# Hadamard feed-forward: first cross-block step moved to TensorE, GpSimd out of the half-tile units, ScalarE rounding all rows

**Trace summary.** The page is one execution under the profiler, slowest core; times in us unless marked ns, Lnnn a source line. Parts: engine busy times, 40 slices in busy tenths (PEclk is TensorE's granted clock), DMA queues, the critical chain, the costliest instruction groups (busy, mean ns, idle before and its releaser), DMA issues. The chain is left out here.

```text
span 2108.5 us, 30129 instructions
## 1 busy us (share of the span) xinstructions
PE 1843.8 (87%) x10644; PEld 1284.0 (61%) x10644; DVE 1233.1 (58%) x2706; ACT 828.4 (39%) x1739; POOL 235.7 (11%) x270
## 2 busy tenths in 40 slices
PE   5899999989989998995678874589899899898999
PEld 3566647856865884783345552457657567476776
DVE  4443466547647654655767776876475565654443
ACT  2222263335326325333666664543243243432222
POOL 1111130002003002002100002700000000000221
PEclk9999999999999999997899996899999999998999
DMA  5300010000000000002010003020000000000000
GB/s 233 141 1 1 1 72 1 1 11 1 1 2 10 1 1 11 1 1 90 32 40 12 2 2 150 1 117 1 1 10 0 10 0 0 10 0 0 1 1 20
DMA packets 12498, 52.12 MB, mean 25 GB/s; under 512 B 1888, under 2 KB 3168, under 8 KB 9824
## 3 DMA queue, kind: packets, MB, share of 16 engines
q1 hardware_dynamic: 12384, 50.54, 6.3%
HBM read 49.49 MB, written 1.05 MB: 24 GB/s over the span
## 5 line engine op out<-in xcount | busy, mean ns | idle before, releaser
L676 ACT ACTIVATE l1x_shared<-l1x_ps_s,l1x_small 128x640 f32<-128x640 f32 (+1 forms) x128 | 120.0, 938 | 282.2 <-DVE l1x_small L523 282.2
L521 DVE TENSOR_REDUCE l1x_small<-l1x_ps_s 128x1 f32<-128x640 f32 (+1 forms) x128 | 114.0, 891 | 113.0 <-PE l1x_ps_s L733 113.0
L754 PE MATMUL l1x_ps_o<-l1x_v,l1x_shared 128*128 128x128 f32 x1408 | 178.5, 275 | 1.6 <-DVE l1x_shared L538 1.6
L676 ACT ACTIVATE l3x_shared<-l3x_masked,l3x_small 128x512 f32<-128x512 f32 x128 | 92.4, 722 | 200.9 <-DVE l3x_small L528 200.9
L754 PEld LDWEIGHTS l1x_ps_o<-l1x_v,l1x_shared 128*128 128x128 f32 x1408 | 167.3, 192 | 2.3 <-DVE l1x_shared L538 2.3
L754 PE MATMUL l3x_ps_o<-l3x_v,l3x_shared 128*128 128x128 f32 x1024 | 137.1, 277 | 3.2 <-DVE l3x_shared L538 3.2
L528 DVE CUSTOM_DVE_ANT_0 l3x_masked<-l3x_ps_s,weights 128x512 f32<-128x512 f32 x128 | 88.2, 691 | 83.5 <-PE l3x_ps_s L730 83.5
L730 PE MATMUL l1x_ps_s<-l1x_kT,l1x_qT 128*128 128x512 f32 x256 | 133.3, 603 | 0.0
L730 PE MATMUL l3x_ps_s<-l3x_kT,l3x_qT 128*128 128x512 f32 x256 | 132.6, 600 | 0.0
L754 PEld LDWEIGHTS l3x_ps_o<-l3x_v,l3x_shared 128*128 128x128 f32 x1024 | 125.2, 193 | 3.9 <-DVE l3x_shared L538 3.9
L1112 PE MATMUL l0f_ps_u<-weights,l0f_xnT 128*128 128x512 f32 (+1 forms) x320 | 126.4, 538 | 0.0
(11 more groups left out here) (410 smaller groups left out, 3680.1 us busy)
## 6 DMA issues: line engine op xcount, KB each, us to landing
weights<-in_ctxT SPq DMA_DIRECT2D x12, 512.0 KB, 4.1
weights<-in_l0f_d SPq DMA_DIRECT2D x1, 2176.0 KB, 22.9
weights<-in_l0f_g SPq DMA_DIRECT2D x1, 2112.0 KB, 15.6
weights<-in_l0f_u SPq DMA_DIRECT2D x1, 2112.0 KB, 19.9
l0x_ctxT<-in_ctxT SPq DMA_DIRECT2D x4, 512.0 KB, 9.7
l0x_ctx<-in_ctx SPq DMA_DIRECT2D x4, 512.0 KB, 10.4
weights<-in_l1x_wq SPq DMA_DIRECT2D x1, 2048.0 KB, 11.2
weights<-in_l1x_wo SPq DMA_DIRECT2D x1, 2048.0 KB, 15.6
```

The costliest lines, as they stand in the source:

```text
L521: c = link(nc.vector.tensor_reduce(negmax[:, u:u + 1], ps_s[:, u % 2, 0:keys(j)], AX_X, ALU.max, negate=True))
L676: nc.scalar.activation(probs[:, u % 2, 0:keys(j)], src, ACT.Exp, bias=negmax[:, u:u + 1], scale=query_rs(u) if rope else -1.0, accum_out=r ...
L754: last = nc.tensor.matmul(ps_o[:, h, :], probsT[:, u % 2, k, :], v[:, k, g * HD:(g + 1) * HD], start=(k == 0), stop=(k == n - 1))
```

**Starting point.**

- time, median of 3 runs: 2107.38 us (2107.01 to 2107.59)
- the profiled execution's own time: 2110.24 us
- its span: 2108.5 us
- mean granted TensorE clock: 0.954
- busy in the span: TensorE matmul, VectorE, ScalarE, GpSimd: 1843.8, 1233.1, 828.4, 235.7 us
- `l1f`: first instruction, last row's sum into the residual: 974.81, 1043.5 us
- `l2f`: first instruction, last row's sum into the residual: 1285.48, 1387.0 us

**Reference program.**

```python
def fwht(x):                       # over the last dimension, n = 1024
    h = 1
    while h < n:
        x = x.reshape(-1, n // (2 * h), 2, h)
        a, b = (x[..., 0, :], x[..., 1, :])
        x = jnp.stack([a + b, a - b], axis=-2).reshape(-1, n)
        h *= 2
    return x * (1.0 / np.sqrt(n))

def bitlinear(x, w):
    return einsum('bsh,oh->bso', act_quant(x), weight_quant(w))

def h_bitlinear(x, w):
    return einsum('bsh,oh->bso', act_quant(fwht(x)), weight_quant(w))
...
    # l2f: y = h_bitlinear(silu(bitlinear(x, w_gate)) * bitlinear(x, w_up), w_down)
```

**Modification.**

- The matrix that the transform multiplies with becomes two matrices of 128 x 256, [H, H] and [H, -H]. Two accumulating matmuls give the sum and the difference of a pair of blocks, so that PSUM holds the pairs.
- ScalarE copies only the second pair (256 columns) to SBUF. VectorE makes both halves of the fours from it and the first pair in PSUM. The transform's PSUM buffer is given back by VectorE (`fours_ready`) instead of by ScalarE (`had_taken`).
- GpSimd keeps only the weight rounding of up and down. The rounding of x and of all transformed rows is ScalarE's, in both ternary feed-forwards.

```diff
-            def add_fours(n):
+            def make_fours(n):
                 t, f = n // 2, n % 2
-                dve.wait_ge(pairs_ready, 2 * (n + 1))
+                dve.wait_ge(second_taken, n + 1)
                 if t >= 2:
                     dve.wait_ge(h_turned, 2 * (t - 1))
-                nc.vector.tensor_tensor(fours[:, t % 2, f * HF:f * HF + 2 * P], pairs[:, n % 2, 0:2 * P], pairs[:, n % 2, 2 * P:4 * P],
-                                        ALU.add).then_inc(four_added, 1)
+                for half, op in enumerate((ALU.add, ALU.subtract)):
+                    at = f * HF + half * 2 * P
+                    nc.vector.tensor_tensor(fours[:, t % 2, at:at + 2 * P], ps_e[:, 2 + n % 2, 0:2 * P], second[:, n % 2], op).then_inc(fours_ready, 1)
...
+            if hadamard:
+                for i, sign in enumerate((1.0, 1.0, 1.0, -1.0)):
+                    nc.vector.tensor_scalar(signed[:, i // 2, i % 2], had, sign, None, ALU.mult).then_inc(signed_ready, 1)
...
                     if 5 <= s < N + 5:
-                        add_fours(s - 5)
+                        make_fours(s - 5)
...
             pool.wait_ge(scale_ready, 1)
             near_one(1, up_clipped)
-            pool.wait_ge(sx_ready, 1)
-            for t in range(T):
-                nc.gpsimd.tensor_scalar(xn[:, t, :], xn[:, t, :], row["sx"][:, t:t + 1], ROUND, ALU.mult, ALU.add).then_inc(x_rounded, 1)
             near_one(2, down_clipped)
-            if hadamard:
-                for n in range(N + 1):
-                    if n < N:
-                        pool.wait_ge(had_taken, n + 1)
...
-                        nc.gpsimd.tensor_tensor(out[:, :, 0, :], two[:, :, 0, :], two[:, :, 1, :], ALU.add).then_inc(pairs_ready, 1)
-                        nc.gpsimd.tensor_tensor(out[:, :, 1, :], two[:, :, 0, :], two[:, :, 1, :], ALU.subtract).then_inc(pairs_ready, 1)
...
-            pool.wait_ge(sy_ready, 1)
-            for t in range(1, T, 2):
...
-                nc.gpsimd.tensor_scalar(rounded[:, t % 2], hh[:, t], row["sy"][:, t:t + 1], ROUND, ALU.mult, ALU.add).then_inc(h_rounded, 1)
...
-            def take_had(n):
+            def take_second(n):
                 act.wait_ge(had_psum, n + 1)
                 if n >= 2:
-                    act.wait_ge(pairs_ready, 2 * (n - 1))
-                nc.scalar.copy(blocks[:, n % 2], ps_e[:, 2 + n % 2]).then_inc(had_taken, 1)
-
-            def round_even(t):
+                    act.wait_ge(fours_ready, 2 * (n - 1))
+                nc.scalar.copy(second[:, n % 2], ps_e[:, 2 + n % 2, 2 * P:4 * P]).then_inc(second_taken, 1)
+
+            def round_rows(t):
                 if t >= 2:
                     act.wait_ge(hq_ready, t - 1)
-                    act.wait_ge(h_rounded, t)
                 nc.scalar.activation(rounded[:, t % 2], hh[:, t], ACT.Identity, bias=round_at[:, 0:1],
                                      scale=row["sy"][:, t:t + 1]).then_inc(h_rounded, 1)
...
+            act.wait_ge(sx_ready, 1)
+            for t in range(T):
+                nc.scalar.activation(xn[:, t, :], xn[:, t, :], ACT.Identity, bias=round_at[:, 0:1],
+                                     scale=row["sx"][:, t:t + 1]).then_inc(x_rounded, 1)
...
-            for s in range(0, T + 2, 2):
+            for s in range(T + 1):
                 if s < T:
-                    round_even(s)
-                if s >= 2:
+                    round_rows(s)
+                if s >= 2 and s % 2 == 0:
                     take_odd(s - 1)
...
             def transform(n):
                 pe.wait_ge(hT_ready, n + 1)
                 if n >= 2:
-                    pe.wait_ge(had_taken, n - 1)
-                for k in range(FC // 2):
-                    last = nc.tensor.matmul(ps_e[:, 2 + n % 2, k * P:(k + 1) * P], hT[:, n % 2, k * P:(k + 1) * P], had[:], start=True, stop=True)
+                    pe.wait_ge(fours_ready, 2 * (n - 1))
+                for pair in range(2):
+                    for k in range(2):
+                        at = (2 * pair + k) * P
+                        last = nc.tensor.matmul(ps_e[:, 2 + n % 2, pair * 2 * P:(pair + 1) * 2 * P], hT[:, n % 2, at:at + P],
+                                                signed[:, k].rearrange("p n d -> p (n d)"), start=(k == 0), stop=(k == 1))
                 last.then_inc(had_psum, 1)
```

More of the change, by code:

```diff
@@ L1204, in ternary_feed_forward @@
             hT = sb("hT", [P, 2, HF])
-            blocks = sb("blocks", [P, 2, HF])
-            pairs = sb("pairs", [P, 2, HF])
+            second = sb("second", [P, 2, HF // 2])
+            signed = sb("signed", [P, 2, 2, P])
             fours = sb("fours", [P, 2, FF])
@@ L1222, in ternary_feed_forward @@
         (xn_ready, sx_ready, x_rounded, xq_ready, xqT_psum, xqT_ready, rows_ready, product_ready, gated_ready, h_ready, square_ready,
-         hT_psum, hT_ready, had_psum, had_taken, pairs_ready, four_added, four_subtracted, h_turned, k_var, k_log, k_ready, sy_ready,
+         hT_psum, hT_ready, had_psum, second_taken, fours_ready, signed_ready, h_turned, k_var, k_log, k_ready, sy_ready,
          h_rounded, hq_ready, hqT_psum, hqT_even, hqT_odd, y_ready, y_added) = (
@@ L1226, in ternary_feed_forward @@
                 "xn_ready", "sx_ready", "x_rounded", "xq_ready", "xqT_psum", "xqT_ready", "rows_ready", "product_ready", "gated_ready",
-                "h_ready", "square_ready", "hT_psum", "hT_ready", "had_psum", "had_taken", "pairs_ready", "four_added",
-                "four_subtracted", "h_turned", "k_var", "k_log", "k_ready", "sy_ready", "h_rounded", "hq_ready", "hqT_psum",
+                "h_ready", "square_ready", "hT_psum", "hT_ready", "had_psum", "second_taken", "fours_ready", "signed_ready", "h_turned", "k_var", "k_log", "k_ready", "sy_ready", "h_rounded", "hq_ready", "hqT_psum",
                 "hqT_even", "hqT_odd", "y_ready", "y_added"))
@@ L1258, in largest @@
                 link(nc.vector.tensor_reduce(row["hmax"][:, t:t + 1], hh[:, t], AX_X, ALU.max, apply_absolute_value=True))
-            def add_fours(n):
+            def make_fours(n):
                 t, f = n // 2, n % 2
-                dve.wait_ge(pairs_ready, 2 * (n + 1))
+                dve.wait_ge(second_taken, n + 1)
                 if t >= 2:
                     dve.wait_ge(h_turned, 2 * (t - 1))
-                nc.vector.tensor_tensor(fours[:, t % 2, f * HF:f * HF + 2 * P], pairs[:, n % 2, 0:2 * P], pairs[:, n % 2, 2 * P:4 * P],
-                                        ALU.add).then_inc(four_added, 1)
+                for half, op in enumerate((ALU.add, ALU.subtract)):
+                    at = f * HF + half * 2 * P
+                    nc.vector.tensor_tensor(fours[:, t % 2, at:at + 2 * P], ps_e[:, 2 + n % 2, 0:2 * P], second[:, n % 2], op).then_inc(fours_ready, 1)
             def add_halves(t):
-                dve.wait_ge(four_added, 2 * (t + 1))
-                dve.wait_ge(four_subtracted, 2 * (t + 1))
+                dve.wait_ge(fours_ready, 4 * (t + 1))
                 a, b = fours[:, t % 2, 0:HF], fours[:, t % 2, HF:FF]
@@ L1390, in _ @@
             near_one(1, up_clipped)
-            pool.wait_ge(sx_ready, 1)
-            for t in range(T):
-                nc.gpsimd.tensor_scalar(xn[:, t, :], xn[:, t, :], row["sx"][:, t:t + 1], ROUND, ALU.mult, ALU.add).then_inc(x_rounded, 1)
             near_one(2, down_clipped)
-            if hadamard:
-                for n in range(N + 1):
-                    if n < N:
-                        pool.wait_ge(had_taken, n + 1)
[L1399 to L1403, removed]
-                        nc.gpsimd.tensor_tensor(out[:, :, 0, :], two[:, :, 0, :], two[:, :, 1, :], ALU.add).then_inc(pairs_ready, 1)
-                        nc.gpsimd.tensor_tensor(out[:, :, 1, :], two[:, :, 0, :], two[:, :, 1, :], ALU.subtract).then_inc(pairs_ready, 1)
[L1406 to L1412, removed]
-            pool.wait_ge(sy_ready, 1)
-            for t in range(1, T, 2):
-                if t >= 2:
-                    pool.wait_ge(hq_ready, t - 1)
-                pool.wait_ge(h_rounded, t)
-                nc.gpsimd.tensor_scalar(rounded[:, t % 2], hh[:, t], row["sy"][:, t:t + 1], ROUND, ALU.mult, ALU.add).then_inc(h_rounded, 1)
         @block.scalar
@@ L1485, in _ @@
                     if 4 <= s < N + 4:
-                        take_had(s - 4)
+                        take_second(s - 4)
                 elif s >= 2 and s % 2 == 0:
@@ L1566, in _ @@
             pe.wait_ge(up_ready, 1)
+            if hadamard:
+                pe.wait_ge(signed_ready, 4)
             for s in range(N + (4 if hadamard else 0)):
```

**After the run.** The edit cost 1.2% of the run time.

| | before | after |
|---|---|---|
| time, median | 2107.49 us (2107.01 to 2110.34) | 2134.11 us (2132.15 to 2136.41) |
| ratio, 95% interval | | 1.0124 (1.0106 to 1.0141) |
| span of the profiled execution | 2108.5 us | 2131.6 us |
| busy: TensorE matmul, VectorE, ScalarE, GpSimd | 1843.8, 1233.1, 828.4, 235.7 us | 1859.3, 1234.4, 841.0, 170.8 us |

What follows compares the result with a forecast made beforehand. TensorE was taken to bound the Hadamard loop first, later VectorE and GpSimd; after the change, a serial chain. Plus 21.5 us in that span and minus 3.2 us outside it gave 2125.5 us, range 2118 to 2131.

Steps and rivals of the forecast that it cites:

- the chain: Hadamard unit loop: products, SiLU, gating, fours and transform run serially, 5.1 us a step instead of 2.19.
- eleven steps: Hadamard unit loop, steps 5 to 15 at 5.1 us each: 56 us.
- the first two wide transforms: Hadamard unit loop: the first two transforms of doubled width add 1.7 us.
- what follows the eleven steps: End of the Hadamard loop: VectorE finishes three tiles and the row scales, 12.4 us.
- the width of the matmuls: Hadamard transform: streams 256 instead of 128 columns, eight float32 matmuls taking 1.75 us.
- the rival without the wait: Hadamard loop: wait does not bind, steps cost TensorE's 3.04 us, kernel about 2103 us; faster was given 0.04.
- the terms outside the loop: Both feed-forwards, start and end: rounding by ScalarE saves 0.3 us and some 1.3 us in each, together 3.2 us.
- The step that failed at the start: Start of both feed-forwards: ScalarE rounding x saves 1.3 us, GpSimd's earlier weight work takes most back, 0.3 us net each.
- The step that failed at the end: End of both feed-forwards: rounding by ScalarE alone, 1.24 us a row, saves some 1.3 us each.

Runs made afterwards that it cites:

- the rounding part alone: Kernel before, with rounding of x and all transformed rows moved to ScalarE, GpSimd going straight on to the down weights: 2112.24 us, ratio 1.0005.

**Why the kernel got slower, and where the prediction was right and wrong.**

**The cause.** The kernel takes 1.0124 times as long because TensorE's Hadamard transform now waits for work that stands behind a result of the same step. In step s TensorE issues the products of unit s and then the transform of unit s-3. The change lets that transform start only when VectorE has made the fours of unit s-5, and VectorE's program makes them in its step s, after the gating of unit s, which needs SiLU and, before that, the products of step s. Since both engines work in order, the step is the sum of the links: 5.09 us, where it had been 2.19 us early in the loop and 2.65 us on average over ten steps. TensorE stands idle for 1.82 us of each. With the copy of the second pair and the fours one step earlier, and nothing else altered, the wait was gone, the step was 3.03 us, the row scales came 20.3 of the added 21.8 us earlier and the kernel took 1.0020 times the time of before. Those 20.3 us are the number that shows the cause.

**Right: the direction, the chain and its length.** The forecast found this chain in the program's order and priced it at 5.1 us a step from durations of the trace before; it measured 5.09, with small misses that cancel (products to SiLU 1.28 us where 1.17 were reckoned, the transform 1.62 where 1.75). It put the row scales of the Hadamard feed-forward 21.2 us later, 21.5 from the loop less 0.3 at the start; they came 21.8 us later. Term by term: eleven steps 55.9 us (56 forecast), the first two wide transforms 1.6 (1.7), what follows the eleven steps 13.0 (12.4).

**Right: the width of the matmuls is a smaller matter.** Doubling the columns was to add 0.86 us to the chain. With the columns halved again and the wait kept the step fell to 4.25 us, by 0.84, and the two feed-forwards still took 11.2 us more than before.

**Half right: the rival without the wait.** If the wait did not bind, a step was to cost TensorE's 3.04 us and the kernel was to take about 2103 us, less than before. With the release one step earlier the step was 3.03 us, but the kernel took 1.0020 times the time of before (1.0008 to 1.0032), so without the wait, too, the change gained nothing here.

**Wrong: the terms outside the loop.** The forecast took off 3.2 us for them: 0.3 us at the start of each feed-forward and 1.3 us at the end of each. Measured, the first products came 1.36 and 1.56 us later, and the ends, from the scales to the last residual sum, gained 0.11 us (17.88 to 17.77) in the feed-forward without the transform and 0.86 us (18.65 to 17.79) in the Hadamard one. Over both feed-forwards the kernel lost 21.5 us where 18.3 were forecast. Of these 3.2 us, 2.1 lie in the feed-forward without the transform (0.5 us longer, where 1.6 less were forecast), 0.4 in the end of the Hadamard one and 0.6 ahead of its row scales.

- The step that failed at the start was the price of an overlap. Rounding x on ScalarE was to save 1.3 us, "most of which GpSimd's earlier weight work [...] takes back": noticed, and priced at 1.0 us. It cost 3.2 us: the normalisation of x went from 5.96 to 9.19 us in the Hadamard feed-forward and from 4.33 to 7.56 us in the other. With GpSimd's rounding of the down weights held back until all of x was clipped, the first products of both started 3.2 us earlier (20.11 and 19.67 us) and the two feed-forwards took 6.65 us less. So the move of x's rounding to ScalarE was worth more than the 1.3 us forecast, 1.9 and 1.7 us at the first products, and the overlap lost nearly twice that. Starting the down weights at the scales of x changed nothing (first products at 23.39 and 22.74 us), since the overlap only moved to VectorE's work on the gate weights, 1.23 us each alone and 2.75 and 2.79 us beside GpSimd. Part of the late start was made up by luck, through something that the forecast had no term for: TensorE's granted clock rose from 0.5 to 1.0 26.5 us after the start of the Hadamard feed-forward and not 30.0, and with the rounding part alone the sixth products came only 0.06 us later than before.
- The step that failed at the end was the assumption that the alternation of ScalarE and GpSimd set the pace of the rows in both feed-forwards. It did so only for the first rows; in the later ones VectorE, which clips, copies, sums and takes the moments, works almost without a gap before and after: four successive late clips of the Hadamard feed-forward began within 5.2 us before (1378.23 to 1383.44 us) and 5.4 us after (1397.94 to 1403.30 us). With the rounding part alone the Hadamard feed-forward's end did gain the forecast 1.33 us, the other's again only 0.11; why the changed kernel keeps less of it isn't shown.
- The rounding part alone, put on the kernel before, changed nothing that can be measured in the kernel's time (1.0005, 0.9992 to 1.0017). Its losses and gains cancel: in the traces the two feed-forwards together took 0.8 us less than before.

**Wrong: the range.** 2134.1 us lies 8.6 us above the forecast of 2125.5 us and 3.1 us above the range's upper end. Of the 8.6 us the terms just named are 3.2, and 0.3 is rounding in the forecast's own sum (2107.5 and 18.3 make 2125.8). The other 5.1 us (the measured 26.6 less 21.5) lie outside the two feed-forwards, for which the forecast had no term and no room. Either miss alone would have left the time inside the range of 2118 to 2131 us. The unchanged sublayers together took 1938.3 us in the trace before and 1939.9 us after, so 1.6 of the 5.1 us show in a trace; over all eight traced kernels this part ranged from 1938.3 to 1943.9 us with the same code. The remaining 3.5 us separate the profiled executions from the medians: the one of before took 2110.24 us, 2.75 above the median of 2107.49, that of after 2133.34, 0.8 below its own. The 2107.49 us are themselves a low draw: 34 later runs of the kernel before took 2107.83 to 2116.61 us, with medians of 2111.38 and 2112.47 us in two groups. Against these the changed kernel's 2134.11 us would be 22 to 23 us more, about what the two feed-forwards lost; but it wasn't run beside them. A kernel that was, the one with the down weights started at the scales of x, took as long in the two feed-forwards (191.9 us against 191.7) and 25.1 us more than the kernel before by the medians. So whether any of the 5.1 us belongs to the change stays open.

**What to carry to other kernels.**

When a buffer's release moves from one engine to another, write down for each engine what stands ahead of the release in its own step, and follow it back; if it reaches the waiting engine's work of the same step, the pipeline has become a loop and the step is the sum of its links. Making the release one step earlier took no further work or buffer here and was worth 1% of the kernel. A range should also have room for the code that nobody touches: here it took 1938.3 to 1943.9 us in eight traces. And when work is taken off GpSimd, look at what GpSimd does next: work that starts earlier can land on VectorE's path, and the place for it is a stretch in which VectorE waits anyway.

**What the runs showed of the hardware.**

**One VectorE operation stands still for the whole of a GpSimd operation.** The eight normalising operations of the Hadamard feed-forward took, from the tile's view of the kernel before and of the kernel after (duration ns min/median/max):

```profile
L1314 DVE TENSOR_SCALAR l2f_xn<-resid,moments,l2f_small x8: 383/402/2069, 1290.5 to 1296.0; 128x256 f32<-128x256 f32 x8
```

```profile
L1316 DVE TENSOR_SCALAR l2f_xn<-resid,moments,l2f_small x8: 384/1192/2070, 1289.4 to 1298.1; 128x256 f32<-128x256 f32 x8
```

One of them alone is 0.38 to 0.40 us; beside GpSimd the longest is 2.07 us, about as long as GpSimd's operation of 2.04 us. With two GpSimd operations in the stretch two of the eight are long, 2.07 and 2.06 us; with four GpSimd operations four are, 2.07, 2.05, 1.98 and 2.06 us, and the others still take 0.38 to 0.40. Two more GpSimd operations, 4.0 us of work, cost VectorE 3.2 us. The Trainium skill, SBUF — State Buffer, section SBUF: two separate sides, says that the port pair that GpSimd shares with VectorE, for the VectorE operations that need it, is "an exclusive lock, not a bandwidth split", held for a whole instruction. These rows agree: one held-up operation for each GpSimd operation, not eight slightly slower ones.

**It goes both ways, and depends on the operation.** The sum of the halves, both inputs in SBUF, took 1154 ns on average (at most 1.24 us) in the kernel before and 682 ns with GpSimd out of the loop; GpSimd's difference of the fours took 0.73 us beside VectorE's gating and 1.18 us beside its difference of the halves. VectorE's maximum of 1024 columns was 1.22 us in both kernels, and its gating, with one input in PSUM, 684 ns before and 691 after. So what an overlap costs has to be read for each pair of operations.

**The time of the same kernel goes with its granted clock.** Of 34 runs of the kernel before, the 12 with a mean granted clock of 0.953 or more had a median of 2108.9 us, the 22 with 0.952 or less one of 2112.7 us. What moves the clock from run to run isn't shown.
